# Attention over blocks of queries: the features split in place, scores and products in pairs, the denominators inverted by way of DRAM

## The diff under test

- TensorE takes units in pairs: the scores of two units, then the products of two, then what stands beside them (`pair`). The first units, made while the first pair of images is being prepared, stay single.
- The features are split on their PSUM bank, with no copy of them in SBUF; the last part is written by the subtraction itself.
- The denominators are copied to SBUF, and the bank is free from then on. For all blocks but the last they are written to DRAM, read back as 128x7, inverted by VectorE, written to DRAM, and read back repeated over 64 partitions each.
- GpSimd multiplies with the inverse. ScalarE multiplies with gamma while it copies the products out of PSUM, and sums what it writes for the check that all is finite. GpSimd's running sum of the outputs is gone.
- The steps within a block are ordered anew, the extra tile of values goes through the unused columns of the scores' bank, and GpSimd adds up 5 tiles instead of 6 (8 instead of 9 in blocks 8 to 12).

```diff
+EXTRA_AT = 14
 FIRST_SAMPLE, FIRST_TURN = 18, 20
-def steps_at(prepares):
-    if prepares:
-        return {"features": 2, "split": 3, "keep_values": 4, "denominators": 5, "invert": 8, "scale": 9,
-                "turn_features": 12, "keep_features": 14, "sample": 15, "shift": 16,
-                "turn_queries": 18, "keep_queries": 19, "extra": 20, "keep_extra": 22}
-    return {"denominators": 6, "invert": 7, "scale": 8, "sample": 12, "shift": 13, "turn_queries": 15,
-            "keep_queries": 16}
+ALWAYS = ("denominators", "keep_denominators", "sample", "shift", "turn_queries", "keep_queries", "invert")
+def steps_at(a):
+    if a < BLOCKS:
+        return {"features": 2, "keep_values": 5, "split": 5, "denominators": 9, "keep_denominators": 11,
+                "sample": 12, "shift": 13, "turn_queries": 15, "keep_queries": 16, "invert": 17,
+                "turn_features": 17, "keep_features": 20}
+    if a == BLOCKS:
+        return {"features": 2, "keep_values": 5, "split": 5, "turn_features": 9, "keep_features": 12,
+                "denominators": 13, "keep_denominators": 15, "sample": 16, "shift": 17,
+                "turn_queries": 18, "keep_queries": 19, "invert": 20}
+    return {"denominators": 4, "keep_denominators": 7, "sample": 8, "shift": 10, "turn_queries": 12,
+            "keep_queries": 13, "invert": 14}
...
-        return [1, 5, 9, 13, 16, 19]
-    return [1, 4, 6, 9, 11, 14, 16, 19, 21] if a < LAST else [1, 3, 6, 8, 11, 13, 16]
+        return [1, 5, 9, 13, 17]
+    return [1, 4, 7, 10, 13, 16, 19, 21] if a < LAST else [1, 3, 6, 8, 11, 13, 16]
...
+    def extra_of(self, B, u):
+        if B < BLOCKS:
+            return self.early_h[:, 0:2 * CH].rearrange("p (i n) -> p i n", i=2)
+        return self.s_ps[:, u % 2, :, 448:512]
...
+            def turn_denominators(a):
+                sp.wait_ge(s["den_kept"], a + 1)
+                for i in range(2):
+                    sp.dma_start(mem.den_hop[i:i + 1, :], mem.den[CH * i:CH * i + 1, :]).then_inc(s["den_out"], 16)
+                sp.wait_ge(s["den_out"], 32 * (a + 1))
+                sp.dma_start(mem.den_spread[:, :], mem.den_hop.rearrange("i (p j) -> (i p) j", j=SPREAD))\
+                    .then_inc(s["den_in"], 16)
+                sp.wait_ge(s["inverted"], a + 1)
+                sp.dma_start(mem.rden_hop.rearrange("i (p j) -> (i p) j", j=SPREAD), mem.rden_spread[:, :])\
+                    .then_inc(s["rden_out"], 16)
+                sp.wait_ge(s["rden_out"], 16 * (a + 1))
+                after(sp, s["scaled"], a)
+                for i in range(2):
+                    sp.dma_start(mem.rden[CH * i:CH * i + CH, :], mem.rden_hop[i:i + 1, :].to_broadcast([CH, BP]))\
+                        .then_inc(s["rden_in"], 16)
...
             def turn_features(B, bank):
-                pe.wait_ge(s["stacked"], B + 1)
+                pe.wait_ge(s["stacked"], 2 * (B + 1))
...
+                if first and extra_in(a, m) is not None:
+                    extra(extra_in(a, m), u)
...
+            def pair(u):
+                for v in (u + 2, u + 3):
+                    if begun + 2 < v < total_units:
+                        scores(v)
+                for v in (u, u + 1):
+                    if v < total_units:
+                        weighted(v)
+                for v in (u, u + 1):
+                    if v < total_units:
+                        beside(v)
...
-                    pe.wait_ge(s["scaled"], a)
+                    if a < BLOCKS:
+                        pe.wait_ge(s["queries_kept"], Q + 1)
                     turn_features(B, bank)
                 elif step_at(a, "denominators", m):
                     if B is not None:
-                        pe.wait_ge(s["h_kept"], B + 1)
+                        pe.wait_ge(s["stacked"], 2 * (B + 1))
+                        if a == BLOCKS:
+                            pe.wait_ge(s["features_kept"], B + 1)
                     pe.wait_ge(s["o_copied"], a)
                     denominators(a - 1)
                 elif Q is not None and step_at(a, "sample", m):
-                    pe.wait_ge(s["scaled"], a)
-                    if B is not None:
-                        pe.wait_ge(s["features_kept"], B + 1)
+                    pe.wait_ge(s["den_kept"], a)
...
+            for u in range(done, total_units, 2):
+                pair(u)
...
+                check = {}
+                if first:
+                    check["accum_out"] = mem.sums[:, ALL + a:ALL + a + 1]
+                    if a == 0:
+                        act.wait_ge(s["gamma_loaded"], 16)
+                act.activation(mem.o[:, a % 2, :], mem.o_of(a)[:, 0:BP], ACT.Copy, scale=mem.gamma[:, :], **check)\
+                    .then_inc(s["o_copied"], 1)
...
-                act.wait_ge(s["fg_read"], B + 1)
+                act.wait_ge(s["features_done"], B + 1)
...
+                fg = made_fg(made).rearrange("p t (i k d) -> p t i k d", i=2, k=2)
                 stack = mem.stack[:, B % STACKS, :, :, :]
-                slots = [stack[:, k, :, 0:SHIFT0].rearrange("p n (j d) -> p n j d", d=FEAT) for k in range(2)]
-                fg = mem.fg_raw[:, :].rearrange("p (n k d) -> p k n d", k=2, d=FEAT)
-                rest = [mem.rest[:, n, :, :, :] for n in range(2)]
-                def copies(k, places, source):
-                    to = slots[k][:, :, places, :]
-                    dve.tensor_copy(to, source.unsqueeze(2).to_broadcast([128, 2 * NT, to.shape[2], FEAT]))\
+                slots = [stack[:, k, :, 0:SHIFT0].rearrange("p (t i) (e d) -> p t i e d", i=2, d=FEAT) for k in range(2)]
+                def copies(k, places):
+                    to = slots[k][:, :, :, places, :]
+                    dve.tensor_copy(to, fg[:, :, :, k, :].unsqueeze(3).to_broadcast([128, NT, 2, to.shape[3], FEAT]))\
                         .then_inc(s["parts"], 1)
-                def part(n):
-                    j = (1, 4)[n]
-                    return stack[:, :, :, j * FEAT:(j + 1) * FEAT]
-                if j == 0:
+                if 0 in steps:
                     dve.wait_ge(s["features_done"], B + 1)
-                    after(dve, s["split"], B)
-                    dve.tensor_copy(mem.fg_raw[:, :].rearrange("p (t n) -> p t n", n=FG), made_fg(made))\
-                        .then_inc(s["fg_read"], 1)
+                    dve.wait_ge(s["h_kept"], B + 1)
                     if B == 0:
                         dve.wait_ge(s["stack_set"], 1)
                     after(dve, s["turned"], B - STACKS + 1)
                     if B >= STACKS:
                         dve.wait_ge(s["g_turned"], B - STACKS + 1)
                         dve.memset(stack[:, 1, :, SHIFT0:KROWS], 0.0)
-                    dve.wait_ge(s["fg_read"], B + 1)
-                    copies(0, slice(0, 3), fg[:, 0, :, :])
-                    copies(1, slice(1, 6, 2), fg[:, 1, :, :])
-                elif j == 1:
+                    copies(0, slice(0, 3))
+                    copies(1, slice(1, 6, 2))
+                if 1 in steps:
                     dve.wait_ge(s["parts"], 4 * B + 2)
-                    after(dve, s["stacked"], B)
-                    dve.tensor_tensor(rest[0], fg, part(0), ALU.subtract).then_inc(s["split"], 1)
-                elif j == 2:
-                    dve.wait_ge(s["split"], B + 1)
-                    copies(0, slice(3, 5), rest[0][:, 0, :, :])
-                    copies(1, slice(2, 5, 2), rest[0][:, 1, :, :])
-                elif j == 3:
+                    for k in range(2):
+                        dve.tensor_tensor(fg[:, :, :, k, :], fg[:, :, :, k, :], slots[k][:, :, :, k, :], ALU.subtract)\
+                            .then_inc(s["rest"], 1)
+                if 2 in steps:
+                    dve.wait_ge(s["rest"], 2 * (B + 1))
+                    copies(0, slice(3, 5))
+                    copies(1, slice(2, 5, 2))
+                if 3 in steps:
                     dve.wait_ge(s["parts"], 4 * B + 4)
-                    dve.tensor_tensor(rest[1], rest[0], part(1), ALU.subtract).then_inc(s["rest"], 1)
-                else:
-                    dve.wait_ge(s["rest"], B + 1)
-                    dve.tensor_copy(slots[0][:, :, 5, :], rest[1][:, 0, :, :])
-                    dve.tensor_copy(slots[1][:, :, 0, :], rest[1][:, 1, :, :]).then_inc(s["stacked"], 1)
-            def split(B):
-                for j in range(SPLIT_STEPS):
-                    split_step(B, j, mem.early_made)
+                    for k in range(2):
+                        dve.tensor_tensor(slots[k][:, :, :, (5, 0)[k], :], fg[:, :, :, k, :],
+                                          slots[k][:, :, :, (3, 2)[k], :], ALU.subtract).then_inc(s["stacked"], 1)
...
+            def keep_denominators(a):
+                dve.wait_ge(s["den_done"], a + 1)
+                after(dve, s["den_out"], 32 * a)
+                dve.tensor_copy(mem.den[:, :], mem.den_of(a)[:, 0:BP]).then_inc(s["den_kept"], 1)
             def invert(a):
```

(126 more changed lines are left out.)

40 lines of the change are left out of this document (15 added, 25 removed).

## The computation

```python
# x: (32, 56, 56, 64) float32, taps: (3, 3, 64)
x = depthwise_conv3x3(x, taps without the centre, SAME) + x
f, g, h = x @ F, x @ G, x @ H            # 8, 8 and 64 features for each of the 3136 positions
beta = softmax(g @ f.T, axis=-1)         # 3136 x 3136 for each image
out = gamma * (beta @ h) + x
```

## Baseline

| | before |
|---|---|
| time, median of 3 | 550.93 us |
| the profiled execution, its time | 551.1 us |
| its span on the slowest core (all: 542.2 to 549.3 us) | 549.3 us |
| TensorE busy | 500.3 us, 91% |
| VectorE busy | 453.8 us, 83% |
| ScalarE busy | 357.5 us, 65% |
| GpSimd busy | 343.4 us, 63% |
| the exponential of a unit, 128x896 on ScalarE | 919 ns |
| the reciprocal of a block, 128x448 on VectorE | 2966 ns |
| bytes moved over the span | 13 GB/s |

### Its profile

One profiled execution on the slowest core, in us unless ns is written; L12 is line 12 of the kernel. 1 busy time (PEld: TensorE's weight loads), 2 busy tenths in 40 slices (PEclk: granted clock), 3 DMA queues, 4 the chain that ended last, 5 costly groups with the idle time before them and its releaser, 6 DMA issues.

```text
span 549.3 us, 7323 instructions; the slowest of 8 cores (542.2 to 549.3 us)
## 1 busy us (share of the span) xinstructions
PE 500.3 (91%) x2496; PEld 150.9 (27%) x2496; DVE 453.8 (83%) x517; ACT 357.5 (65%) x443; POOL 343.4 (63%) x256
## 2 busy tenths in 40 slices
PE   7696869799899899898998999999999999999990
PEld 3444322123223222232232232222222222222220
DVE  6889999988988989879889788686776768686795
ACT  6385554666567576575675767767677777777760
POOL 5853994992975947929939336373755737474630
PEclk9688888989899899899898999999999999999996
DMA  8000000000000000000000000000000000000000
GB/s 234 32 2 1 1 0 1 1 18 0 2 17 1 1 18 0 18 0 1 17 1 2 17 1 18 2 18 0 18 0 1 17 2 17 2 17 1 2 17 20
DMA packets 3641, 7.38 MB, mean 13 GB/s; under 512 B 656, under 2 KB 3344, under 8 KB 3472
## 3 DMA queue, kind: packets, MB, share of 16 engines
q1 hardware_dynamic: 3600, 6.88, 3.9%
HBM read 3.66 MB, written 3.21 MB: 13 GB/s over the span
## 4 chain that ended last, share of the span: by engine, by line
PE 64%; DVE 25%; issue 8%; ACT 1%; DMA 1%; POOL 0%; DVEq 0%; SPq 0%
PE turn_ps L474 41%; PE s_ps L448 13%; DVE acc_ps L841 5%; DVE turn_ps L851 4%; DVE stack L751 2%; DVE y L701 2%; PE turn_ps L469 2%; DVE stack L713 2%; PE turn_ps L307 2%; PE turn_ps L482 1%; PE turn_ps L387 1%; DVE acc_even L800 1%; DVE acc_odd L800 1%; DVE rest L740 1%; DVE scaled L864 1%
## 5 line engine op out<-in xcount | busy, mean ns | idle before, releaser
L591 ACT ACTIVATE p<-s_ps 128x896 f32<-128x896 f32 x336 | 307.1, 919 | 105.5 <-PE s_ps L448 100.7
L474 PE MATMUL turn_ps<-p,h 128*64 128x448 f32 x1344 | 336.5, 580 | 0.0
L841 DVE TENSOR_TENSOR acc_ps<-acc_ps,p 128x896 f32<-128x896 f32 x191 | 209.1, 1095 | 35.8 <-ACT p L591 25.1
L970 POOL TENSOR_TENSOR acc_pool<-acc_pool,p 128x896 f32<-128x896 f32 x68 | 141.9, 2087 | 37.9 <-ACT p L591 36.7
L448 PE MATMUL s_ps<-fg 51*128 51x448 bf16 x672 | 123.7, 365 | 2.4 <-ACT p L591 1.9
L970 POOL TENSOR_TENSOR acc_pool<-p 128x896 f32<-128x896 f32 x13 | 27.9, 2145 | 117.0 <-ACT p L591 70.9
L448 PEld LDWEIGHTS s_ps<-fg 51*128 51x128 bf16 x672 | 32.2, 93 | 245.4 <-issue 199.5
L955 POOL TENSOR_TENSOR y<-y,tap_out 128x448 f32<-128x448 f32 x70 | 85.9, 1227 | 21.5 <-ACT tap_out L607 15.6
L474 PEld LDWEIGHTS turn_ps<-p,h 128*64 128x64 f32 x1344 | 69.4, 138 | 66.9 <-ACT p L591 33.3
L950 POOL TENSOR_SCALAR tap_out<-x,taps 128x448 f32<-128x448 f32 x56 | 45.3, 808 | 0.0
L307 PE MATMUL turn_ps<-ident_b,stack 128*128 128x128 bf16 (+1 forms) x168 | 18.2, 237 | 29.5 <-DVE scaled L864 14.5
(11 more groups left out here) (84 smaller groups left out, 303.2 us busy)
## 6 DMA issues: line engine op xcount, KB each, us to landing
out<-out_block SPq DMA_DIRECT2D x14, 224.0 KB, 2.0
x<-in_x SPq DMA_DIRECT2D x1, 1682.0 KB, 10.6
x<-in_x SPq DMA_DIRECT2D x6, 232.0 KB, 6.6
x<-in_x SPq DMA_DIRECT2D x1, 290.0 KB, 3.4
w<-in_w SPq DMA_DIRECT2D x1, 208.0 KB, 5.1
taps<-in_taps SPq DMA_DIRECT2D x1, 4.5 KB, 3.2
gamma<-in_gamma SPq DMA_DIRECT2D x1, 0.5 KB, 6.9
```

The source lines that it names most:

```text
L474: mm = pe.matmul(mem.o_of(a)[ch, 0:BP], mem.h[:, q, m, ch], mem.p[:, (a * FULL + m) % SLOTS, i, :], start=(m == 0), stop=False)
L591: act.activation(mem.p[:, n % SLOTS, :, :], mem.s_ps[:, u % 2, :, 0:BP], ACT.Exp)\
L841: dve.tensor_tensor(to, before, tile, ALU.add).then_inc(s["dve_sums"], 1)
L970: pool.tensor_tensor(mem.acc_pool[:, :, :], before, tile, ALU.add).then_inc(s["pool_sums"], 1)
```

## Forecast, written ahead of the run

The prediction took TensorE to bound the kernel where the pairs act. From 551 us it took 21 for pairs, 20 for feature turning and clock, and 3 for VectorE's lighter work: 507 us, range 490 to 527.

## Timing with the edit

Change in run time: -8.3%.

The changed kernel takes 504.48 us (median of 4 runs, 502.08 to 505.9) against 550.52 us for the kernel before in the same sessions: a ratio of 0.917, 95% interval 0.912 to 0.921, 46 us less. The profiled execution has a span of 501.8 us on its slowest core, against 549.3 us.

The account below looks back on a forecast made before the run.

Parts of the forecast that it names:

- TensorE bounds the kernel, and a pair saves some 0.2 us: TensorE busy without a gap where pairs act; grouping saves some 0.2 us per pair, 33 us for 167 pairs.
- ScalarE takes back 12 us, 21 us remain for the pairs: In the pairs, ScalarE's other jobs hold TensorE; 12 us comes off the 33 us, leaving 21 us.
- the 0.4 us forecast: In the pairs, every other ScalarE job (copies, up to four a block) holds TensorE by some 0.4 us.
- The turning of the features no longer waits for the block that VectorE inverts and scales, and the clock stays up: 20 us: Six TensorE waits, 14.5 us, gone; clock 1.00 for 0.95 from 110 to 320 us, up to 10 us; counted 20.
- VectorE's lighter work, mostly the reciprocal, matters only in the first 75 us, for 3 us: VectorE loses about 4 us a block, gains a 1.1 us addition; matters only in the first 75 us, 3 us.
- The trips over DRAM run beside all this, and the end hardly changes: DRAM trips run beside the other work; the end, with its own reciprocal, hardly changes; no saving counted.
- The sum: Whole kernel: 551 - 21 - 20 - 3 = 507 us.

## Afterwards

### Why the prediction was right, and where a step of it was not

The main cause of the 46 us is that TensorE's own stream sets the time and the change shortened it in two ways at once. Units in pairs are worth 28.9 us with the rest of the change in place (single units put back: 533.4 us against 504.5). The rest without the pairs is worth 16.6 us, from 550.0 us; it lies in blocks 1 to 6, where TensorE's wait of 2.4 us a block for the scaled output, and the half clock behind it (a granted clock of 0.50 for some 3.5 us), are gone. The two need each other. On the kernel before, the pairs alone brought 11.5 us and nothing in blocks 1 to 6. The new order of steps also needs the short split of the features on their PSUM bank: with the split put back into SBUF and the order kept, the kernel took 541.8 us, 37.3 us more. That order makes the denominators wait for the split, which a split in SBUF does not need, so this is its cost in this order and not what PSUM gains under any order. The smaller parts of the change (gamma on ScalarE, the product on GpSimd, the extra tile of values, fewer tiles for GpSimd) were not taken apart.

- **TensorE bounds the kernel, and a pair saves some 0.2 us.** Right, a little small: 2.40 us for two single units became 2.14 us, 0.26 us, because the products gain 0.14 us and the scores 0.12 us by standing side by side. Over 167 pairs that is 43 us, not 33.
- **ScalarE takes back 12 us, 21 us remain for the pairs.** Right in kind, 8 us too small in its result: the pairs' share measured 28.9 us. Spread over all blocks, 21 us is 1.6 us a block. Blocks 1 to 6 had just that (9.9 us for the six); blocks 8 to 12, where no features are prepared, had 2.6 us each, of 3.2 us that the streams of their 12.5 pairs give. TensorE's waits for exponentials were at most 0.5 us long, about the 0.4 us forecast, but they were only 13, 5.4 us in all. From 110 to 320 us TensorE was idle for 6.5 us, and not at all with single units; the rest of the 14 us between 43 and 28.9 was not traced.
- **The turning of the features no longer waits for the block that VectorE inverts and scales, and the clock stays up: 20 us.** Right in size, though it took more than moving the wait. With single units put back, the changed kernel had blocks 1 to 6 shorter by 19.3 us than the kernel before, and in blocks 2 to 6 no gaps and a clock of 1.00. In the kernel before, turning the features two units later also removed the wait and held the clock at 1.00, but brought only 11.9 us in blocks 1 to 6 and, as block 7 grew by 2.8 us, 10.2 us in all: TensorE then waited 6.0 us for exponentials, and VectorE was busy for up to 33.2 of 35 us. The other 7.4 us come from the other parts of the change.
- **VectorE's lighter work, mostly the reciprocal, matters only in the first 75 us, for 3 us.** This step failed. It priced the lighter work by the reciprocal and did not name the split of the features. Of VectorE's busy time the reciprocals gave up 36 us (41.5 to 5.5), the split 46 us (5.1 us a block to 1.8, in 14 blocks). With the reciprocal at 448 columns again, and no DRAM trips, the kernel took 509.9 us, 5.4 us more, and 3.6 us of that in the end. The split was the larger matter: put back, in the new order, it cost 23 us in blocks 1 to 6, beyond the first 75 us. What counts there is when the split ends, not how much VectorE has to do: without the DRAM trips VectorE was busy for up to 32.6 of 35 us, and blocks 1 to 6 did not grow. Block 0 itself ended only 1.1 us earlier in the changed kernel, not 3, and 2.0 us later with single units put back.
- **The trips over DRAM run beside all this, and the end hardly changes.** Right: 21 GB/s, no wait of TensorE behind them, and 14.9 us from the last product to the end of the span in both. GpSimd waited 34.4 us for the inverse, and TensorE never for GpSimd's result.
- **The sum.** 507 us against 504.5 measured is closer than its terms, and that is luck: the pairs were put at 21 us and measured 28.9, the rest at 23 us (20 and 3) and measured 16.6, and the two misses nearly cancel. The terms were also added as if they were independent. In the kernel before they are not: pairs and a later turning of the features together took 532.0 us, with blocks 1 to 6 at 219.0 us, longer than with the later turning alone (214.7). There ScalarE's copy of the values waited for VectorE to read the features, up to 2.4 us, and held up the next exponential. In the changed kernel ScalarE goes first and the split is short; that it is this which lets both gains stand was not tried by itself.

The Trainium skill, "SBUF — State Buffer", under "Who interferes with whom", says that VectorE's casts can take a port pair that GpSimd shares, when their operands meet the conditions, that whoever holds it keeps it for the whole instruction, and that a two-input operation of VectorE with both inputs in SBUF contends with GpSimd's reads. The trace agrees: the casts from SBUF took 0.21 to 2.13 us beside a busy GpSimd, two of them ending 0.08 us after GpSimd's addition, and those from PSUM never more than 0.36 us. No run took GpSimd's work away beside a split in SBUF, so this cause is read from the rows and not shown by an experiment.

### What to carry to other kernels

When TensorE has no gaps, look at the order of its groups: equal groups side by side were cheaper here by a tenth. But in the kernel before, the regrouping alone brought 11.5 us of the 28.9 us that it brought with the rest of the change, so shorten the chains that feed it in the same change. Judge small work of VectorE on a chain by its worst duration in the trace, not its mean or the engine's busy share, and let it read PSUM where GpSimd is busy in SBUF. A wait of TensorE is to be counted with the slow clock behind it, an estimated 1.8 us behind 2.4 us here. And when a sum comes out right, look at its terms: here two misses of 8 and 6 us cancelled.

### What the runs showed of the hardware that was not expected

- A gap of 2.36 us on TensorE was followed by a granted clock of 0.50 for about 3.5 us; with one such gap in each, windows of 35 us had a mean clock of 0.95, without them 1.00.
- The cost of a group depends on its neighbours: eight float32 product matmuls in a row took 1.66 us, two groups of four with scores between them 1.80 us; the scores of two units took 0.48 us together and 0.59 us apart.
- A reciprocal of 128x448 took 2.97 us on VectorE and one of 128x7 0.19 us, but putting the wide one back in 13 blocks, off TensorE's path, cost only 5.4 us in all.
